# A two-layer graph network kernel: reordered products, lists and aggregates, and constant matmuls moved

### What is the reference?

```python
h = relu(layernorm(x))
# layer 0: filter network over the edges, e = A = adj
g  = exp(coeff * (e[..., None] - offsets)**2)         # 64 gaussians per edge
Wf = (ssp(g @ W1.T + b1) @ W2.T + b2) * A
rf = h @ Wa.T
y  = einsum('bjf,bijf->bif', rf, Wf * A)
x  = x + ssp(y @ Wd1 + bd1) @ Wd2.T + bd2
# layer 1: two steps over the dense graph
h = relu(layernorm(x))
for _ in range(2):
    h = swish((adj @ h) @ W + b)
x = x + h
```

### What was edited?

On TensorE, the 14 groups of eight constant matmuls in the first three steps and the 52 behind the last `into_features` go; 50 are put behind the last but one `layer(s, 2)`, in the same step. The wide visits of even step slot 4 and of odd step slot 8 move behind the filters of slots 4 and 6; the second layer product, the adjacency transposes and `into_hidden` move ahead of their slot's filters. On VectorE, even steps put the first statistics ahead of the residual, the second layer's aggregates ahead of `zs`, and the gate input ahead of the distances; odd steps put the keys ahead of the owners and the softplus ahead of the lists of tiles 6 and 7. On ScalarE the copy of the last chunk goes ahead of the neighbours' copy, and the second softplus stage ahead of the hidden Ln.

```diff
@@ tensor
     both(lambda k: mm(psA[:, k, :], dsp[:, k, :], Wd2T)).then_inc(S["ep"], 1)
-    if last_pair(s):
-        keep_warm(psT[:, 0, 0, :], 52)
...
     if last_pair(s) and n == 1:
         keep_warm(psT[:, 0, 0, :], 44)
+    if last_pair(s + 2) and n == 2:
+        keep_warm(psT[:, 0, 0, :], 50)
 def expands(b, t):
     e, u = filter_tile(b, t)
-    if b.n < 3 and (b.n, t) != (0, 0):
-        keep_warm(psY[:, 3, :], 8)
@@ tensor, even_step
     expands(b, 2)
-    filter_pair(b, 2)
     if s_2.within(NB):
         layer(s_2, 2)
+    filter_pair(b, 2)
     scatter_pair(b, 2)
     expands(b, 4)
+    if q.within(NB):
+        adjacency(q)
+    filter_pair(b, 4)
     if (b + -2).within(NB):
         first_product(b, (b + -2).pair, 0)
-    filter_pair(b, 4)
-    if q.within(NB):
-        adjacency(q)
     scatter_pair(b, 4)
@@ tensor, odd_step
         first_product(b, (b + -2).pair, 1)
-    filter_pair(b, 4)
     if s_d.within(NB):
         into_hidden(s_d)
+    filter_pair(b, 4)
     scatter_pair(b, 4)
     expands(b, 6)
     filter_pair(b, 6)
     if f.within(NB):
         features(f)
+    if (b + -2).within(NB):
+        first_product(b, (b + -2).pair, 2)
     scatter_pair(b, 6)
     expands(b, 8)
-    if (b + -2).within(NB):
-        first_product(b, (b + -2).pair, 2)
     filter_pair(b, 8)
@@ vector, even_step
+    if f.within(NB):
+        statistics(f, 0)
     if s_e.within(NB):
         residual(s_e)
-    if f.within(NB):
-        statistics(f, 0)
...
     if f.within(NB):
         statistics(f, 1)
+    if s_e.within(NB):
+        statistics2(s_e, 1)
     if s_2.within(NB):
         silu(s_2.pair, 2, 0)
-    if s_e.within(NB):
-        statistics2(s_e, 1)
...
     lists_and_messages(b, 2)
+    if s_2.within(NB):
+        silu(s_2.pair, 2, 1)
     if nxt.within(NB):
         distances(nxt)
-    if s_2.within(NB):
-        silu(s_2.pair, 2, 1)
@@ vector, odd_step
+    if q.within(NB):
+        keys(q)
     if nxt.within(NB):
         owners(nxt)
-    lists_and_messages(b, 6)
     if s_d.within(NB):
         softplus(s_d.pair)
-    if q.within(NB):
-        keys(q)
+    lists_and_messages(b, 6)
     lists_and_messages(b, 8)
@@ scalar, even_step
+    chunk_copies(b, 9)
     if s_e.within(NB):
         neighbours_out(s_e, 1)
-    chunk_copies(b, 9)
@@ scalar, odd_step
         silu(s_1.pair, 1, 1)
+    if s_d.within(NB):
+        softplus_of_d(s_d.pair, 1)
     if f.within(NB):
         hidden(f.pair, 1, 1)
     chunk_copies(b, 7)
-    if s_d.within(NB):
-        softplus_of_d(s_d.pair, 1)
```

### What does the profiler show before the change?

The page is one execution under the profiler, slowest core; times in us unless marked ns, Lnnn a source line. Parts: engine busy times, 40 slices in busy tenths (PEclk is TensorE's granted clock), DMA queues, the critical chain, the costliest instruction groups (busy, mean ns, idle before and its releaser), DMA issues.

```text
span 781.6 us, 21140 instructions
## 1 busy us (share of the span) xinstructions
PE 759.8 (97%) x5844; PEld 668.7 (86%) x5844; DVE 645.1 (83%) x2863; ACT 645.8 (83%) x1283; POOL 350.9 (45%) x611
## 2 busy tenths in 40 slices
PE   7899999999999999999999999999999999999993
PEld 6778898988889898888989888898988889898883
DVE  5678889888888888888888888889888888888752
ACT  3667898889889888988988898898889889888853
POOL 5724355544445554444555444455544445531111
PEclk9999999999999999999999999999999999999997
DMA  3111112111211211121121122112112211110200
GB/s 112 56 56 55 36 59 63 50 39 62 63 45 58 62 45 44 62 64 44 56 63 51 39 62 63 43 58 63 50 39 62 63 45 50 49 48 27 56 8 15
DMA packets 47027, 40.70 MB, mean 52 GB/s; under 512 B 4800, under 2 KB 38208, under 8 KB 46912
## 3 DMA queue, kind: packets, MB, share of 16 engines
q1 hardware_dynamic: 46912, 39.35, 16.9%
HBM read 34.81 MB, written 4.52 MB: 50 GB/s over the span
## 4 chain that ended last, share of the span: by engine, by line
PE 89%; issue 5%; POOL 2%; ACT 1%; DVE 1%; DMA 1%; SPq 0%; POOLq 0%; ACTq 0%; DVEq 0%
PE psT L333 43%; PE psY L333 19%; PE psM L333 13%; PE psX L333 11%; PE psX L401 1%; PE psM L418 1%; PE psM L429 1%; DMA eb<-edge_values 0%; ACT KG L952 0%; DMA cst<-in_packed 0%; POOL xb L1186 0%; POOL h L1124 0%; DVE Wsc L641 0%; POOL rs L1109 0%; DVE msg L649 0%
## 5 line engine op out<-in xcount | busy, mean ns | idle before, releaser
L333 PE MATMUL psT<-parts,Q 128*128 128x384 f32 (+1 forms) x1280 | 265.8, 329 | 2.4 <-DVE Wsc L641 1.1
L641 DVE SCALAR_TENSOR_TENSOR Wsc<-KG,cst,psT 128x128 f32<-128x128 f32 x640 | 196.0, 344 | 43.8 <-ACT KG L952 42.3
L952 ACT ACTIVATE KG<-psT 128x512 f32<-128x512 f32 x320 | 188.7, 590 | 39.8 <-PE psT L333 39.7
L333 PEld LDWEIGHTS psT<-wT,hid 128*128 128x128 f32 x1280 | 168.8, 190 | 59.8 <-issue 59.3
L333 PE MATMUL psT<-wT,hid 128*128 128x128 f32 x1280 | 204.2, 282 | 1.1 <-ACT hid L906 0.8
L333 PE MATMUL psY<-Wsc,msg 128*128 128x128 f32 x1280 | 195.0, 275 | 0.0
L333 PEld LDWEIGHTS psT<-parts,Q 128*128 128x128 f32 x1280 | 190.2, 190 | 5.4 <-issue 3.1
L649 DVE SCALAR_TENSOR_TENSOR msg<-psT,eT,KG 128x128 f32<-128x128 f32 x640 | 194.1, 345 | 0.6 <-PE psT L333 0.2
L333 PEld LDWEIGHTS psY<-Wsc,msg 128*128 128x128 f32 x1280 | 168.4, 192 | 0.7
L1105 POOL TENSOR_SCALAR tt<-mv 128x2 f32<-128x2 f32 x32 | 7.5, 233 | 290.0 <-DVE mv L631 290.0
L901 ACT ACTIVATE ex<-psX,cst 128x768 f32<-128x768 f32 (+1 forms) x96 | 92.2, 961 | 12.6 <-PE psX L333 12.6
(11 more groups left out here) (102 smaller groups left out, 1191.8 us busy)
## 6 DMA issues: line engine op xcount, KB each, us to landing
eb<-edge_values SPq DMA_DIRECT2D x128, 160.0 KB, 3.1
adjin<-in_adj SPq DMA_DIRECT2D x32, 128.0 KB, 3.0
xin<-in_x SPq DMA_DIRECT2D x32, 128.0 KB, 2.9
xpost<-in_x SPq DMA_DIRECT2D x32, 128.0 KB, 2.9
out<-res SPq DMA_DIRECT2D x32, 128.0 KB, 2.8
edge_values<-erow SPq DMA_DIRECT2D x64, 5.0 KB
iota<-in_slots SPq DMA_DIRECT2D x1, 320.0 KB, 5.9
cst<-in_packed SPq DMA_DIRECT2D x1, 320.0 KB, 6.2
```

Source lines behind the costliest of these rows:

```text
L333: return nc.tensor.matmul(o, a, b, start=start, stop=stop)
L641: v.scalar_tensor_tensor(Wsc[b.p4][:, t * P:(t + 1) * P], KG[b.p4][:, t, 0, :], tcol[:, t:t + 1], psT[:, bank(b, t), 1, :], ALU.is_equal, ...
L952: a(KG[b.p4][:, t - 1:t + 1, :, :], psT[:, k:k + 2, 0:3:2, :], ACT.Copy).then_inc(S["gc_d"], 1)
```

### What were the times without the change?

| | value |
|---|---|
| profiled execution, span | 783.41 us, 781.6 us |
| PE busy | 759.8 us (97%) |
| DVE busy | 645.1 us (83%) |
| ACT busy | 645.8 us (83%) |
| POOL busy | 350.9 us (45%) |
| chain that ended last | PE 89%, issue 5%, POOL 2% |
| granted TensorE clock, whole span | 0.994 |
| granted clock, 766 to 768 us | 0.50 |

### What was predicted before the run?

The prediction took TensorE, 97% busy, to set the pace in the body. From 784.6 us it took 3.4 (end) and 2.0 (start) and added 3 (body waits): 782.2, say 782.0 us, range 778.5 to 788.0.

### Faster or slower?

Change in run time: -0.76%.

The changed kernel took 778.89 us (median of 4 runs, 778.04 to 780.13) against 784.39 us for the kernel before in the same comparison. The ratio is 0.9924, with a 95% interval of 0.9895 to 0.9954: 0.76% faster. The prediction was 782.0 us. The profiled execution of the changed kernel was the slowest of its four, at 780.13 us; that of the kernel before, at 783.41, was about one microsecond under its median, so the two traces differ by 3.3 us and the medians by 5.5.

The account below looks back on a forecast made before the run.

Parts of the forecast that it names:

- The step for the end: Behind the last into_features: aggregates and what follows about 2.7 us sooner, full clock gives back about 0.7; minus 3.4 us.
- The step for the start: First steps: removing 14 groups of eight constant matmuls recovers an estimated 2.0 of 7 us, if the clock stays at 1.00.
- The step that failed: Body, odd to even step: softplus waits for its Ln, delaying TensorE's next expansion; 0.1 us in some 31 pairs, plus 3.
- such a second wait: Body: a similar small wait may arise where the adjacency transposes follow z2's addition by less; no separate size given.
- moving the wide products: Body, TensorE: putting a wide product behind the filters removes no column and no weight load, so nothing gained by itself.
- The wait that was feared: Odd steps: softplus, needing the Ln, holds lists and messages of tiles 6 and 7 past the next expansion's start; 0.1 us.

### Why was the prediction wrong?

The kernel became 0.76% faster (interval 0.46 to 1.05%). The forecast was 0.3% faster, most likely within half a per cent; the measured 778.89 us lies inside the range of 778.5 to 788.0, but at its edge and outside the half per cent held likeliest.

**The main cause of the gain is the end.** In the last steps 52 constant matmuls stood ahead of the second layer's product, z2. `zs`, VectorE's reading of z2, waited for it, ScalarE's three functions waited for `zs`, and both the last aggregates (behind `zs` on VectorE) and the last normalization (behind those functions on ScalarE) waited in turn. From the last `into_features` product (start 758.34 us before, 758.87 after) to the last result the trace has 18.99 us before and 15.24 after. With the two edits of the end alone, the constants moved behind z2 and the aggregates ahead of `zs`, the time fell by 0.52% (0.39 to 0.66%), 4.2 us. With only the constants moved it fell by 0.44%, and the end took 15.88 us; with only the aggregates moved it fell by 0.19%, and the end took 17.85. So the place of the constants is worth most of it, and the order of the aggregates little once the constants are out of the way.

**The step for the end was right, its mechanism half named.** The prediction expected the last aggregates 2.7 us sooner and 0.7 us from a clock that stays at 1.00, 3.4 together. The neighbour product starts 4.70 us behind the `into_features` product instead of 7.46, which is 2.76; from its start to the next `zs` it takes 2.00 us at the full clock instead of 2.99 with the clock at 0.50, another 1.0. Together 3.75. But the aggregates alone were named as what waited; moved alone, they leave the normalization behind ScalarE's functions of `zs`, and the last neighbour product gains only 0.66 us on the `into_features` product (6.80 instead of 7.46).

**The step for the start was right within its noise.** The prediction took 2.0 us for 14 removed groups of constant matmuls in the first steps, which hold about 7 us of TensorE's queue. Removed alone they gave 0.32% (0.19 to 0.44%), 2.5 us. TensorE then waits for VectorE in their place, 0.4 to 1.2 us at a time. The prediction's condition, that the clock stays at 1.00, mattered. From the first expansion to the offsets of step 3 the kernel before took 27.12 us. The changed kernel with the softplus put back behind the lists, its clock at 1.00 all through, took 24.29; so even at the full clock only about 2.8 of the 7 us come back. The changed kernel itself took 26.72 with two spells of 3.4 us at 0.50, and the kernel with only these constants removed took 27.29 with two such spells. With the spells little or nothing of the gain is left. The page "TensorE: Matmul & The Clock Gate" of the Trainium skill, in its part on the HAM clock gate, says that activity releases the throttle and that the count of slow matmuls varies from run to run of the same kernel; the traces agree, with 0.50 after thinned matmuls in two profiled kernels and 1.00 in a third, whose TensorE queue is that of one of the two. The four timed executions of the changed kernel took 778.0 and 778.2 us at a mean granted clock of 0.997, 779.6 and 780.1 at 0.993.

**The step that failed is the body: plus 3 us.** The prediction charged 0.1 us in each of 31 pairs of steps, since the softplus in front of the lists of tiles 6 and 7 waits for its Ln. That wait is there, 0.16 us a pair, and a second of 0.07 stands before the adjacency transposes; the prediction had named such a second wait as possible. What was left out, at nothing, is what the reorders take away. The kernel before was read as a body in which TensorE waits for nothing. It had a wait of 0.11 us a pair, for messages held up by a chunk copy that stood behind the neighbours' copy on ScalarE, and in the changed order, where that copy starts 0.3 us sooner against the expansions, it is gone. This is read from the rows of both kernels; no run changes that copy's place alone. The transposes became 0.05 cheaper. So the period of two steps grew by 0.06 us only, from 22.80 to 22.86, and the last steps gave back 0.85 us. In the traces the body is 0.35 us longer than before; the reorders alone, with all constants and the last aggregates in their old places, measured 0.15% faster (0.06 to 0.24%), about 1.2 us. Replacing plus 3 in the prediction's sum by either figure gives about 779.5 or 778.0 us, around the measured 778.89.

That moving the wide products gains nothing by itself fits the rows. TensorE starts them 0.79 us after an expansion in the kernel before, where other work starts after 0.58, and 0.65 us after filters or the features product in the changed kernel, where other work starts after 0.45: about 0.2 us more in both places.

The three parts measured apart come to 0.99% (0.52, 0.32 and 0.15), the whole to 0.76% with an interval that holds that sum. The 1.2 to 1.5 us between what the trace and the timing say of the reorders is not explained. A trace is one execution: among four traces that keep the constants of the first steps and have no fall of the clock there, the first expansion starts between 11.9 and 12.7 us, and the stretch from it to the offsets of step 3 takes 26.9 to 27.9 us. Differences of one microsecond between two traces are within that.

**The wait that was feared is not one wait.** With the softplus put back behind the lists, the changed kernel loses the 0.16 us wait at the boundary from odd to even step. But the adjacency transposes then start 0.79 instead of 0.65 us after their slot's expansion, and the period of two steps stays at 22.86 us. They overwrite the bank that `zs` reads, and `zs` is the limit behind that wait. So the price of that edit could not be read from the boundary alone, neither before nor after.

### What carries over to other kernels?

Filler work that keeps an engine's clock up belongs behind the last product that anything waits for: 52 constant matmuls, 3.1 us long, in front of one product held two other engines' queues. Moving them behind it took 3.1 us off the end in the trace and 3.9 off the time. Where they stood, TensorE then idled for 3.4 us, and the clock fell all the same. When an item waits at the end, follow every queue that its results pass through: moving the aggregates up in VectorE's queue gained 1.5 us, and what follows them stayed held in ScalarE's. And in a body paced by one engine, compare the start-to-start intervals of one period with the shortest ones of the same kind: waits of 0.1 us do not appear in a list of waits, yet they are what a reorder removes or adds.

### What did the runs show of the hardware that was not expected?

The clock can fall in the first steps even with the constants in place: the profiled execution of the kernel with only the end's edits had it at 0.50 for 6.8 us from 33.7 us on, and took 784.01 us where its other five took 779.9 to 780.7. In the windows of that execution:

```profile
30.00:40.00 10.00, 7.80 (x46) 5.26 (x45) 4.47 (x21) 5.23 (x9) 6.08 (x10) 0.69 0.16 48
```

Before it fell, a transfer had come late, and TensorE had stood still:

```profile
30.70 0.83 ACT L971 ACTIVATE dsq<-eb,cst 128x640 f32<-128x640 f32 x1 [2.17 <-DMA eb<-edge_values]
...
32.04 0.35 DVE L641 SCALAR_TENSOR_TENSOR Wsc<-KG,cst,psT 128x128 f32<-128x128 f32 x1 [2.45 <-ACT KG L954]
...
32.72 0.85 PE L333 MATMUL psT<-parts,Q 128*128 128x384 f32 x4 [1.59 <-DVE Wsc L641]
```

In the kernel before, ScalarE waited 1.11 us for that transfer and TensorE 0.55 us before that expansion, and the clock stayed. A wait of this length is not enough by itself: the changed kernel with the softplus put back has one of 1.59 us before an expansion in these steps and kept its clock. From the first expansion to the offsets of step 3 the execution with the late transfer took 30.6 us, where the others with the same first steps took 26.9 to 27.9. So the same kernel spreads by some 4 us from what happens in its first 40 us, nearly as much as the whole change is worth.
